# Filler transposes at two starts and a reordered rotary beginning in a six-stage attention kernel

### Which function is being tuned?

```python
# block 1 (x: 64 x 128 x 128, ctx: 64 x 120 x 96)
h = ada_ln(x, t, n1_w); x = attn(h, h, q1, k1, v1, o1_w) + x          # stage 0, plain
h = ada_ln(x, t, n2_w); x = attn(h, ctx, q2, k2, v2, o2_w) + x        # stage 1, plain, cross
h = ada_ln(x, t, n3_w); x = (a * gelu(gate)) @ ff_w2 + x              # stage 2, gated MLP
# block 2
h = ada_ln(x, cond);    x = rope_attn(h, h, sa_wq, sa_wkv, sa_wo) + x # stage 3, rotary
h = ada_ln(x, cond);    x = rope_attn(h, ln(ctx), ca_wq, ca_wkv, ca_wo) + x  # stage 4, rotary, cross
h = ada_ln(x, cond);    x = gelu(h @ ff_w1) @ ff_w2 + x               # stage 5, MLP
# attention: softmax(q k^T / 8) v @ wo; rope: q, k rotated by position
```

### What does the change do?

Nine idle turns stand between the first two transposes and the first q products of stage 0, and forty between the last q/k product and the first scores of stage 3. In the beginning of stage 3 the statistics of the last two items of the MLP and one layer norm move on VectorE behind the rotation of both items, their inverse roots on GpSimd behind the sums, and the last k sum moves from GpSimd to VectorE. In the steps of the plain stages the output product goes ahead of the feeding transpose on TensorE, the fourth q/k copy moves from VectorE to ScalarE, the third group of exponentials goes ahead of the second copy of the attended values, and on GpSimd the second normalisation goes ahead of the low part of h; on VectorE the layer norm goes ahead of the third q/k copy. ATTEND_LAG and OUT_LAG become one number per stage, 1 as before.

```diff
@@ -22,10 +22,9 @@
 QK = 4
 SLOTS = 4
 FLEX = 4
-WARM = (12, 2)
-ATTEND_LAG = 1
-OUT_LAG = 1
-PLAIN_FILLS = ("T0", "T1", "Q0", "Q1", "T2", "T3", "V0", "Q2", "O0", "O1", "Q3", "V1", "TURN", "OUT")
+WARM = (12, 2, 9, 40)
+PLAIN_LAG, ROTARY_LAG = 1, 1
+PLAIN_FILLS = ("T0", "T1", "Q0", "Q1", "T2", "T3", "V0", "Q2", "O0", "O1", "Q3", "V1", "OUT", "TURN")
 ROTARY_FILLS = ("T0", "T1", "Q0", "T2", "T3", "V0", "Q1", "Q2", "O0", "O1", "Q3", "V1", "TURN", "OUT")
 
 
...
@@ -210,6 +209,7 @@
                 st["rfirst"] = rots * NB
                 rots += st["rot"]
                 st["nk"] = J if st["cross"] else N
+                st["lag"] = ROTARY_LAG if st["rot"] else PLAIN_LAG
                 st["lead"], st["fore"] = (2, 0)
                 st["fills"] = ROTARY_FILLS if st["rot"] else PLAIN_FILLS
         for st, after in zip(stages, stages[1:] + [None]):
...
@@ -279,9 +279,9 @@
             if name in ("T0", "T1", "T2", "T3"):
                 return off(st, b, -1) and (pt_copied[i], b + k0)
             if name in ("O0", "O1"):
-                return off(st, b, -ATTEND_LAG) and (o_copied[i], b + (k0 + 1 - ATTEND_LAG))
+                return off(st, b, -st["lag"]) and (o_copied[i], b + (k0 + 1 - st["lag"]))
             if name == "OUT":
-                return off(st, b, -OUT_LAG) and (x_done, b + (s0 + 1 - OUT_LAG))
+                return off(st, b, -st["lag"]) and (x_done, b + (s0 + 1 - st["lag"]))
             if name in ("V0", "V1"):
                 return off(st, b, st["fore"]) and (v_copied[i], b + (k0 + 1 + st["fore"]))
             if name in ("Q0", "Q1", "Q2", "Q3"):
...
@@ -488,11 +488,12 @@
                             input_lower(st, b, b)
                     if st["rot"]:
                         for e in range(st["lead"]):
-                            for i in range(QK):
+                            for i in range(QK - 1 if e == 1 else QK):
                                 rotated(st, st, e, e % 2, e - e % 2, i)
                             if not e:
                                 for b in range(2, SLOTS):
                                     input_lower(st, b, b)
+                            if e == 1:
                                 for b in range(NB - 2, NB):
                                     new_inv_std(stages[st["s"] - 1], b)
                     if st["fore"]:
...
@@ -537,8 +538,8 @@
                     first_spread(*now)
                     spread(*now)
                     norm(*now, 0)
+                    norm(*now, 1)
                     lower(*now)
-                    norm(*now, 1)
                     context_spread(*now)
 
                 def rotary_step(b, slot):
...
@@ -753,9 +754,10 @@
                     qk(*now, 1)
                     exp(*now, 1)
                     values(*now, 0)
+                    exp(*now, 2)
                     attended(*now, 1)
-                    exp(*now, 2)
                     exp(*now, 3)
+                    qk(*now, 3)
                     values(*now, 1)
                     feed(*now)
 
...
@@ -1033,7 +1035,8 @@
                                         add_product(stages[st["s"] - 1], b, 5 + b % 2)
                             elif e and i > 1:
                                 copy_qk(st, st, e, e % 2, e - e % 2, i, 4 + i)
-                        if st["rot"] and not e:
+                        if st["rot"] and e == 1:
+                            rotated(st, st, e, e % 2, e - e % 2, QK - 1)
                             for b in range(NB - 2, NB):
                                 result_statistics(stages[st["s"] - 1], b)
                             layer_norm(st, SLOTS, 0)
...
@@ -1125,12 +1128,11 @@
                     turned(*now, 2)
                     peaks(*now, 2)
                     turned(*now, 3)
+                    center(*now)
                     keys(*now, 2)
-                    center(*now)
                     attended(*now, 0)
                     inverse(*now, 0)
                     peaks(*now, 3)
-                    keys(*now, 3)
                     weights(*now)
 
                 def rotary_step(b, slot):
...
@@ -1340,6 +1342,9 @@
                     if st["s"] == 0:
                         for b in range(2):
                             turn(st, b, b, FED_BANK[b])
+                    if st["s"] == 0:
+                        for _ in range(WARM[2]):
+                            pe.transpose(bank[7][:, 0:P], ident[:, :], ident[:, :])
                     pe.wait_ge(lo_done, 3 * parted.index(st) + (1 if st["s"] == 0 else 3))
                     for e in range(st["lead"]):
                         if e % 2 == 0:
...
@@ -1375,6 +1380,10 @@
                         if e == 0 and st["s"] == 0:
                             for b in range(2, SLOTS):
                                 turn(st, b, b % 2, FED_BANK[b])
+                    if st["rot"]:
+                        pe.wait_ge(qk_copied[0], st["kfirst"] + 1)
+                        for _ in range(WARM[3]):
+                            pe.transpose(bank[0][:, 0:P], ident[:, :], ident[:, :])
                     pe.wait_ge(h_ready, st["first"] + SLOTS)
                     if st["s"] == 0:
                         other_products()
...
@@ -1455,8 +1464,8 @@
                         turn(*fed, (slot + st["fore"]) % 2, flex(st, slot, "TURN"))
 
                 def finish(st, b, slot):
-                    done = off(st, b, -OUT_LAG)
-                    after = mlp_after(st, b, NB + OUT_LAG - 1)
+                    done = off(st, b, -st["lag"])
+                    after = mlp_after(st, b, NB + st["lag"] - 1)
                     if after:
                         pe.wait_ge(f_lo_done, 1 if after["gated"] else 2)
                         up(after, 0, 0, 0)
...
@@ -1481,8 +1490,8 @@
                     attended(*now, 1)
                     qk(*now, 3)
                     values(*now, 1)
+                    finish(*now)
                     feed(*now)
-                    finish(*now)
 
                 def rotary_step(b, slot):
                     now = (st, b, slot)
```

More of the change, by code:

```diff
@@ L510, in spread @@
                 def spread(st, b, slot):
-                    late = off(st, b, -OUT_LAG - 1)
+                    late = off(st, b, -st["lag"] - 1)
                     if late:
@@ L713, in attended @@
                 def attended(st, b, slot, half):
-                    done = off(st, b, -ATTEND_LAG)
+                    done = off(st, b, -st["lag"])
                     if done:
@@ L1302, in attend @@
                     last = pe.matmul(bank[flex(st, par, f"O{half}")][r * DH:(r + 1) * DH, k * N:(k + 1) * N],
-                                     v[0:nk, (par - ATTEND_LAG) % 2, h * DH:(h + 1) * DH], probsT[0:nk, c_, at_, :],
+                                     v[0:nk, (par - st["lag"]) % 2, h * DH:(h + 1) * DH], probsT[0:nk, c_, at_, :],
                                      start=True, stop=True)
```

### Where does the old version spend its time?

One profiled execution on the slowest core, in us unless ns is written; L12 is line 12 of the kernel. 1 busy time (PEld: TensorE's weight loads), 2 busy tenths in 40 slices (PEclk: granted clock), 3 DMA queues, 4 the chain that ended last, 5 costly groups with the idle time before them and its releaser, 6 DMA issues.

```text
span 3460.4 us, 118892 instructions
## 1 busy us (share of the span) xinstructions
PE 3418.0 (99%) x39075; PEld 3141.8 (91%) x39075; DVE 2686.3 (78%) x7136; ACT 2699.1 (78%) x11030; POOL 1904.3 (55%) x2124
## 2 busy tenths in 40 slices
PE   9999999999999999999989999999999999999999
PEld 8999999999999999999979988898899999999989
DVE  7777777777777777777878888888888888888843
ACT  6777777777777777776667777777888888888878
POOL 4444444444444444445566666666666666666644
PEclk9999999999999999999999999999999999999999
DMA  6000000000000000000000000000000000000001
GB/s 148 0 0 0 0 0 0 0 18 2 0 0 0 0 0 0 0 13 13 0 2 0 0 0 0 0 0 0 10 9 1 0 0 0 0 0 0 1 13 37
DMA packets 32845, 23.16 MB, mean 7 GB/s; under 512 B 12834, under 2 KB 29284, under 8 KB 32740
## 3 DMA queue, kind: packets, MB, share of 16 engines
q1 hardware_dynamic: 32451, 20.76, 2.4%
q10 hardware_dynamic: 288, 1.05, 0.1%
HBM read 17.61 MB, written 4.19 MB: 6 GB/s over the span
## 4 chain that ended last, share of the span: by engine, by line
PE 97%; issue 1%; POOL 1%; ACT 1%; DVE 0%; POOLq 0%; DVEq 0%; ACTq 0%
PE bank L1289 14%; PE bank L1234 14%; PE bank L1302 14%; PE bank L1312 13%; PE bank L1236 11%; PE bank L1235 11%; PE bank L1279 7%; PE bank L1265 7%; PE bank L1334 3%; PE bank L1227 1%; ACT probs L657 0%; PE bank L1229 0%; POOL probs L446 0%; POOL h_lo L459 0%; DVE rot_mul L985 0%
## 5 line engine op out<-in xcount | busy, mean ns | idle before, releaser
L657 ACT ACTIVATE probs<-bank,neg_max 128x128 f32<-128x128 f32 (+1 forms) x4096 | 1448.2, 401 | 114.7 <-DVE neg_max L944 108.4
L446 POOL TENSOR_TENSOR probs<-probs,inv_sum 128x1024 f32<-128x1024 f32 (+1 forms) x512 | 943.3, 1842 | 478.7 <-DVE inv_sum L951 478.7
L657 ACT ACTIVATION_READ_ACCUMULATOR probs<-bank,neg_max 128x1 f32 x4096 | 1004.6, 245 | 0.0
L944 DVE TENSOR_REDUCE neg_max<-bank 128x4 f32<-128x512 f32 (+1 forms) x1024 | 655.3, 661 | 163.6 <-PE bank L1279 157.5
L985 DVE TENSOR_TENSOR rot_mul<-bank,turns 128x512 f32<-128x512 f32 (+1 forms) x1024 | 646.9, 673 | 7.8 <-PE bank L1236 3.7
L666 ACT ACTIVATE probsT<-bank 120x512 f32<-120x512 f32 (+1 forms) x640 | 377.6, 618 | 279.4 <-PE bank L1289 278.0
L1289 PE MATMUL bank<-ident,probs 128*128 128x128 f32 (+1 forms) x4096 | 586.7, 276 | 6.2 <-POOL probs L446 4.8
L472 POOL TENSOR_TENSOR qT<-rot_mul 128x512 f32<-128x512 f32 x256 | 328.5, 1283 | 404.3 <-DVE rot_mul L985 404.3
L459 POOL TENSOR_TENSOR h_lo<-hT,h_hi 128x128 fp32r<-128x128 f32 x384 | 200.7, 523 | 634.0 <-ACT h_hi L622 344.7
L1302 PE MATMUL bank<-probsT,v 128*64 128x128 f32 (+1 forms) x8192 | 504.1, 276 | 4.7 <-ACT probsT L666 4.1
L1312 PE MATMUL bank<-w_o,oT 128*128 128x128 f32 x4096 | 500.0, 275 | 1.4 <-ACT oT L673 1.4
(11 more groups left out here) (131 smaller groups left out, 6884.2 us busy)
## 6 DMA issues: line engine op xcount, KB each, us to landing
out<-x_all SPq DMA_DIRECT2D x64, 64.0 KB, 1.5
ctx_all<-in_ctx SPq DMA_DIRECT2D x1, 2880.0 KB, 32.8
w_o<-in_L_xcond_o_w SPq DMA_DIRECT2D x2, 512.0 KB, 12.4
rot_mul<-in_L_xcond_sa_wkv SPq DMA_DIRECT2D x2, 512.0 KB, 4.2
w<-in_L_xcond_ff_w SPq DMA_DIRECT2D x3, 256.0 KB, 4.2
w<-in_L_xcond_ca_wkv SPq DMA_DIRECT2D x2, 384.0 KB, 3.4
rot_mul<-in_L_xcond_q ACTq DMA_DIRECT2D x1, 512.0 KB, 3.9
rot_mul<-in_L_xcond_k ACTq DMA_DIRECT2D x1, 512.0 KB, 5.9
```

The lines of the kernel that those rows point to most:

```text
L446: pool.tensor_tensor(pg, pg, r, ALU.mult).then_inc(p_ready, 1)
L657: last = act.activation(probs[:, c_, k, 0:nk], bank[c_][:, k * nk:(k + 1) * nk], ACT.Exp, bias=neg_max[:, par, h:h + 1], accum_out=row_sum ...
L944: dve.tensor_reduce(neg_max[:, par, HC * c_:HC * c_ + HC], bank[c_][:, 0:HC * st["nk"]].rearrange("p (h j) -> p h j", h=HC), AX_X, ALU.max ...
```

### What were the times without the change?

| | before |
|---|---|
| time, median of 3 runs | 3462.61 us (3462.04 to 3463.6) |
| profiled execution, own time | 3462.25 us |
| its span | 3460.4 us |
| TensorE matmul busy | 3418.0 us, 99% |
| VectorE busy | 2686.3 us, 78% |
| ScalarE busy | 2699.1 us, 78% |
| GpSimd busy | 1904.3 us, 55% |
| chain that ended last | TensorE 97%, issue 1%, GpSimd 1%, ScalarE 1% |
| TensorE busy in 400 to 800 us (stage 0) | 400.00 us |
| TensorE busy in 1000 to 1500 us (stage 1) | 500.00 us |
| TensorE busy in 1727 to 1762 us (stage 2 to stage 3) | 20.41 us of 35, granted clock 0.85 |
| TensorE busy in 1762 to 2400 us (stage 3) | 635.05 us of 638 |

### What was expected?

TensorE was taken to bound nearly all of the kernel, with gains only where it idles or runs slow: 3462.6 - 3 (stage 3's beginning) - 1 (start) - 1 (end of stage 1) = 3457.6 us, range 3453.8 to 3461.8.

### What happened to the run time?

About level: a run takes 0.16% less time than it did.

| | before | changed |
|---|---|---|
| time, median of 19 runs | 3461.49 us (3459.06 to 3464.01) | 3456.3 us (3453.84 to 3458.68) |
| ratio, 95% interval | | 0.9984 [0.9977, 0.9991] |
| profiled execution, own time | 3462.25 us | 3458.68 us |
| its span | 3460.4 us | 3456.7 us |

The changed kernel is 5.2 us faster by the medians (3461.49 - 3456.3). Its profiled execution is the slowest of its 19 runs, so the two traces show less: 3.7 us of span.

A forecast was written before the change was run, and what follows sets the result against it.

The forecast's parts named there:

- The chain of the rotary beginning: Beginning of stage 3: with inverse roots out of the way and the last k sum on VectorE, scores start some 1.5 us earlier.
- The first scores at the full clock after forty idle turns: Beginning of stage 3: 64 scores take about 2.1 us instead of 3.72; 1.6 us won if the clock holds.
- The new order of copies in the plain steps: Stages 0 and 1: no shorter steady step, TensorE being always busy; only about one microsecond of room for ScalarE's exponentials.
- The start: Ahead of the first q products of stage 0: nine idle turns raise the clock earlier, gaining 1 us.
- The end of stage 1: Earlier exponentials take about 1 us from TensorE's short waits, the longest of them 0.67 and 0.84 us.
- The way to slower: Plain steps: fourth q/k copy on ScalarE delays the next transpose; 0.1 us in 128 steps adds 13 us, giving 3471 us.

### Why the forecast time was met, and which of its steps failed

Measured were 3456.3 us against 3461.49 before, ratio 0.9984 [0.9977, 0.9991]; forecast were 3457.6, within 3453.8 to 3461.8. Direction and size came out, but that they did is in part luck. The three gains that the forecast counted, 3 us in the beginning of stage 3, 1 us at the start and 1 us at the end of stage 1, came to 3.13 us between the two traces (2.23, 0.33 and 0.57). The plain steps, forecast to give nothing, gave 2.05 us net.

**The main cause of the outcome** is two gains of like size in the traces. One is the beginning of stage 3: 1.64 us from the shorter chain of rotations and sums and 0.59 us from the idle turns, up to the third scores. With the new beginnings alone, the plain steps in their old order, the kernel took 3460.14 us against 3463.85 before. The other is 2.24 us from the first to the last scores of stage 1 (766.11 to 763.87 us). It needs two parts of the change together: with only the feeding transpose put back ahead of the output product on TensorE, the distance was 766.26 us, and with only the old orders of ScalarE and VectorE put back it was 767.40. With GpSimd's old order it was 763.38.

- *The chain of the rotary beginning: 1.5 us.* Right. From the first k product to the scores it was 12.20 us and is 10.56. With statistics, roots and the last sum put back alone it was 12.22. By GpSimd's rows 1.0 us of it is the roots and some 0.65 the last sums.
- *The first scores at the full clock after forty idle turns: 1.6 us.* Right for the scores (3.72 to 2.07 us; 3.79 with the turns taken out), mis-sized as a gain. The granted clock fell to 0.50 in the next item instead, and from first to third scores 0.59 us was kept between the two traces. Against the changed kernel without the forty turns it was 0.9 us, and 1.9 in the two kernels in which the second fall did not come, though the waits ahead of it were as long.
- *The new order of copies in the plain steps should not shorten a steady step.* This step failed. It was argued from TensorE's being busy all the time, 500.00 us of 500 in stage 1. But a step of stage 1 is 12.16 us and not 12.20: the twelve q products in it took 1.38 us from first to last start and take 1.34 now, without a wait in either trace. With GpSimd's order undone 1.34 us stayed. With TensorE's own order undone 1.38 came back. With ScalarE's and VectorE's undone it was about 1.35, but in every second step the products started some 0.1 us later, and the gain was lost. Why the pace of products follows the place of a transpose some 3 us earlier stays open. So does whether it is that place or the bank it writes, which changed with it.
- *The start: 1 us.* Not borne out in this size. Between the two traces it was 0.33 us, and with the nine turns taken out the first scores started at 20.79 us, earlier than the 21.42 of the changed kernel. The first 24 products are shorter with the turns in the mean (3.9 us of seven kernels, 4.9 of three). From the first product to the first scores the means are 9.18 and 10.06 us, but the starts of the scores differ by 0.2 us only, so the gain stays open between the two.
- *The end of stage 1: 1 us from earlier exponentials.* Mis-sized: 0.57 us (168.87 to 168.30 us from the last scores to the last group of MLP products ahead of stage 3). Of the two long waits that were to shrink, the one of 0.67 us for ScalarE went, and the one of 0.84 us for GpSimd's normalised probabilities stayed, at 0.88. With ScalarE's and VectorE's order undone the distance was 168.92.
- *The way to slower: the fourth copy on ScalarE holds up TensorE by 0.1 us in each of 128 steps.* It came in the first step alone, with a wait of 1.52 us, and made that step 1.06 us longer; with ScalarE's and VectorE's old order the step was 9.18 us again. A steady step has the room: it is 12.04 us in stage 0, where it was 12.05.

The two traces add up to the third scores of stage 3: -0.33 at the start, +1.06 in the first step, -0.87 in the rest of stage 0, -2.24 in stage 1, -0.57 at its end, +1.06 up to the first k product, -1.64 in the chain, -0.59 to the third scores; together -4.12 us. The second +1.06 is hardly the change's: TensorE's list there is the same in all ten kernels, and two kernels with the new chain and the forty turns lack it. That stretch took 9.8 to 9.9 us in six of ten kernels and 10.7 to 10.9 in the four others, by how long its products ran at the slow clock. Those four are also the four in which the clock fell again behind the first scores, so the two losses, about 1 us each, came together or not at all in the six kernels with the new chain and the forty turns. The traced run of the changed kernel had both; what sets them off stays open. Behind the third scores nothing was changed. There the trace loses 1.65 us to the last scores and gains some 1.2 up to the end, where products of the last MLP stood 0.21 us apart for a while in the trace before (granted clock 0.50 from 3342 to 3345 us). Ten kernels with the same rotary steps spread over 1545.0 to 1547.1 us from the third to the last scores; what spreads them stays open.

### What carries over to other kernels?

An engine shown busy all of the time can still run its instructions closer together: measure the distance between the starts of one kind of instruction in a step, not only the waits. Filler work can hold the clock through one wait, and the clock can still fall in the next item, as it did here in four of six kernels; so count the gain some items later, and in more than one kernel. When several engines' orders change together, undo one at a time: here the gain of stage 1 needed two of them. And when a copy moves to an engine that is busy with a long group, look at the first step: it took 9.17 us here where a steady one took 12.05, and the copy had no room in it.

### What was not expected of the hardware?

The twelve q products of a step of stage 1 took 1.38 or 1.34 us by the order of two other pieces of TensorE's work and the banks that go with it, with the granted clock at 1.00 and GpSimd working beside them or not. The rows show such a difference as no wait: they called TensorE busy for 500.00 us of 500 before. The Trainium skill, page "Perfetto Trace Analysis", section "Tensor Engine Instruction (MATMUL, LD_WEIGHTS)", says that a matmul's end in the profile is computed from its size and not observed; the trace agrees, since the product rows at the two distances carry the same 0.28 us.

The clock also held over 1.85 us of idle time behind the turns (granted clock 1.00, scores of 2.07 us). Behind 3.49 us it was still 1.00 in the wait and 0.72 while the scores ran (2.77 us); after 6.18 us without turns it was 0.50, and the scores took 3.79 us.
